# Layer norm, attention and a routed expert layer: an expert's rows fetched in quarters and turned by VectorE instead of TensorE

### What does this kernel compute?

```python
# x: (8, 4096, 1024) f32, one batch element a core
xn = layernorm(x)                                # no scale, no shift
Q, K, V = xn @ Wq.T + bq, xn @ Wk.T + bk, xn @ Wv.T + bv
attn = softmax(Q @ K.T / 32) @ V                 # full 4096 x 4096 scores
chosen = argmax(xn @ gate_w.T, axis=-1)          # one of 8 experts for a row
ffn = xn + (xn @ expert_w[chosen].T)             # 1024 x 1024 each
out = x + attn + ffn
```

### What does the change do?

- An expert tile's rows are no longer one indirect DMA of 128 whole rows (2 KB each) but four of 128 quarter rows (512 B each), into seven rotating places. Partition `32q + i` of piece `g` holds quarter `q` of row `32g + i`, so that VectorE's transpose in squares of 32x32 gives the turned rows; the expert weights' order of rows is permuted to match on the host.
- VectorE turns the four pieces in its step `c` of the T job, behind the running maximum of step `c + 20`. TensorE's transposes and ScalarE's copy of a T job are gone. The places of T, H0 and H1 stay.
- Block 8's maxima and its row sums are computed on VectorE, as those of blocks 9 to 15 already were.
- The route (sorting rows by expert) starts 4 steps earlier and is cut in 17 parts; the logits' last units come earlier.
- The end: the two halves of the last block's base are waited for one by one, the last store is cut in two, and the output adds that are still owed go out before the last scatter.

```diff
-MB = 9
+MB = 8
+SLOTS = 7
 LEAD = 20
 NX = 39
-R0 = 106
-C0 = R0 + 19
+R0 = 102
+C0 = 125
 SKIP = 65536.0
-ROUTE_AT = {R0 + s: k for k, s in enumerate((0, 3, 4, 5, 6, 7, 8, 9, 10, 11, 12, 15))}
+ROUTE_AT = {R0 + s: k for k, s in enumerate((0, 1, 3, 4, 5, 7, 8, 9, 10, 11, 12, 13,
+                                         14, 15, 16, 18, 19))}
 G0 = -2
 
 
-    return min(4 * NT, min(8, (c + LEAD) // 2) + max(0, c - G0) * 9 // 8)
+    return min(4 * NT, min(8, (c + LEAD) // 2) + max(0, c - G0) * 6 // 5)
+PIECES = ((0, 0, 512), (0, 512, 512), (1, 0, 512), (1, 512, 256), (1, 768, 256))
...
-    xg = at("xg", [128, D], BF16, ZB + 16384)
+    xq = [at(f"xq{k}", [128, 256], BF16, o) for k, o in enumerate(
+        [ZB + 16384 + 512 * k for k in range(4)] + [SB + 1280, SB + 3040, SB])]
+    perm4 = [at("perm4a", [128, 96], U32, SB + 3552),
+             at("perm4b", [128, 60], U32, SB + 512)]
...
-                q, h = divmod(n, 2)
+            sy.dma_start(fin[:, 0:D], out_h[S - 256:S - 128, :]).then_inc(ld_fin[0], 16)
+            sy.dma_start(fin[:, D:2 * D], out_h[S - 128:S, :]).then_inc(ld_fin[1], 16)
+            for n, (q, o, w) in enumerate(PIECES):
                 sy.wait_ge(v_fin, n + 1)
-                sy.dma_start(out_h[S - 256 + q * 128:S - 128 + q * 128,
-                                   h * 512:(h + 1) * 512],
-                             fin[:, n * 512:(n + 1) * 512]).then_inc(st_fin, 16)
-            sy.wait_ge(st_fin, 64)
+                sy.dma_start(out_h[S - 256 + q * 128:S - 128 + q * 128, o:o + w],
+                             fin[:, q * D + o:q * D + o + w]).then_inc(st_fin, 16)
+            sy.wait_ge(st_fin, 16 * len(PIECES))
 
...
                 ).then_inc(ld_w[h], 16)
 
-            def gather_x(n):
-                if n >= 1:
-                    g.wait_ge(t_xT, n)
+            xnb4 = s_xnb.rearrange("r (a f) -> (r a) f", a=4)
+
+            def gather_q(q):
+                if q >= SLOTS:
+                    g.wait_ge(v_xT, (q - SLOTS) // 4 + 1)
+                idx = perm4[0][:, q:q + 1] if q < 96 else perm4[1][:, q - 96:q - 95]
                 g.indirect_dma_start(
-                    xg[:], None, s_xnb, bass.IndirectOffsetOnAxis(perm[:, n:n + 1], 0)
-                ).then_inc(ld_xg, 16)
+                    xq[q % SLOTS][:], None, xnb4, bass.IndirectOffsetOnAxis(idx, 0)
+                ).then_inc(ld_xq[q % SLOTS], 16)
 
...
                 for h in (2 * c - 1, 2 * c):
-                    if h in T_AT and T_AT[h] + 1 < NX:
-                        gather_x(T_AT[h] + 1)
+                    if h in T_AT:
+                        for q in range(SLOTS + 4 * T_AT[h],
+                                       min(SLOTS + 4 * T_AT[h] + 4, 4 * NX)):
+                            gather_q(q)
                     if h in H0_AT and H0_AT[h] + 1 < NX:
                         gather_w(H0_AT[h] + 1, 0)
...
                     cast_w(n)
-                if c == R0 + 16:
+                if c == R0 + 18:
                     g.wait_ge(v_perm, 1)
+                    g.wait_ge(t_inv, 1)
+                    g.wait_ge(cw, 16 * 32)
+                    gather_w(0, 0)
+                    gather_w(0, 1)
+                if c == R0 + 20:
                     for p in range(4):
                         g.wait_ge(st_xnb[p], 16 * 8)
                     g.wait_ge(ld_z, 32)
-                    gather_x(0)
                     g.wait_ge(v_perm, 2)
-                    g.wait_ge(cw, 16 * 32)
-                    gather_w(0, 0)
-                    gather_w(0, 1)
+                    for q in range(SLOTS):
+                        gather_q(q)
                     base_stored(NT - 1)
                 if c % 16 == 0 and 16 <= c < NP:
                     owed += [(c // 16 - 1, 0), (c // 16 - 1, 1)]
-                if owed and (scattered in (0, NX) or (c == issued + 2 and scattered < NX - 2)):
+                due = int(bool(owed) and (scattered in (0, NX) or (
+                    c == issued + 2 and scattered < NX - 1)))
+                if due and scattered == NX - 2:
+                    due = len(owed)
+                for _ in range(due):
                     b, q = owed.pop(0)
                     base_stored(2 * b + q)
                     all_scattered()
...
-                    v.wait_ge(t_l, min(b, 9))
+                if b < MB or b == NB:
+                    v.wait_ge(t_l, min(b, MB))
                     v.reciprocal(linv[:], pM[:, 0:2]).then_inc(v_l, 1)
                     return
-                v.wait_ge(v_accf, b - BD)
+                v.wait_ge(v_accf, b - BD) if b > BD else v.wait_ge(p_fold, BD)
                 across(acc[:, 0:256], Alu.add)
                 v.reciprocal(M4[0:32, :], M4[0:32, :])
...
                     v.tensor_scalar(w3[:, :, 1], et, P2, 1.0, op0=Alu.add, op1=Alu.add)
                     v.drain()
                     v.sem_inc(v_perm, 1)
+                if k == 15:
+                    v.wait_ge(t_inv, 1)
+                    v.tensor_copy(t39[:, 0:78], pE[:, 0:78])
+                    v.drain()
+                    v.tensor_scalar(dm, hi, 0.0, SP1, op0=Alu.is_equal, op1=Alu.mult)
+                    v.scalar_tensor_tensor(lo, hi, 128.0, lo, op0=Alu.mult, op1=Alu.add)
+                    v.drain()
+                    v.scalar_tensor_tensor(lo, lo, -128.0, dm, op0=Alu.add, op1=Alu.add)
+                    v.drain()
+                    v.tensor_copy(perm[:], lo)
+                if k == 16:
+                    p4 = cpr[:, 0:156].rearrange("p (n g) -> p n g", g=4)
+                    for g in range(4):
+                        for q in range(4):
+                            v.tensor_copy(p4[32 * q:32 * q + 32, :, g],
+                                          lo[32 * g:32 * g + 32, :])
+                    v.drain()
+                    for half4, cols in zip(perm4, (slice(0, 96), slice(96, 156))):
+                        v.tensor_scalar(half4[:], cpr[:, cols], 4.0, A128, op0=Alu.mult,
+                                        op1=Alu.add)
+                    v.drain()
+                    v.sem_inc(v_perm, 1)
+
+            xT4 = xgT[:].rearrange("p (c g t) -> p g c t", c=8, g=4)
+
+            def turn_x(n):
+
+                if n >= 1:
+                    v.wait_ge(t_H, 2 * n)
+                for k in range(4):
+                    q = 4 * n + k
+                    v.wait_ge(ld_xq[q % SLOTS], 16 * (q // SLOTS + 1))
+                    op = v.transpose(xT4[:, k],
+                                     xq[q % SLOTS][:].rearrange("p (c i) -> p c i", c=8))
+                op.then_inc(v_xT, 1)
 
...
                 if G % 8 == 0:
-                    v.wait_ge(t_l if G <= 64 else v_l, G // 8)
+                    v.wait_ge(v_l, G // 8)
                     v.tensor_tensor(acc[:], P0, P1, op=Alu.add).then_inc(v_sum, 1)
...
                     sub(SUB_AT[c])
+                for h in (2 * c, 2 * c + 1):
+                    if h in T_AT:
+                        turn_x(T_AT[h])
                 G = (c + 3) // 2
                 if c % 2 == 1 and 8 * BD <= G < FIN // 2 and G % 8 > 1:
                     psum(G)
 
-            v.wait_ge(ld_fin, 32)
-            for n in range(4):
-                q, h = divmod(n, 2)
-                v.wait_ge(t_fin, max(n, 1))
-                if n == 0:
-                    v.wait_ge(v_l, NB)
-                v.scalar_tensor_tensor(fin[:, n * 512:(n + 1) * 512],
-                                       pO[q][:, h * 512:(h + 1) * 512], linv[:, q:q + 1],
-                                       fin[:, n * 512:(n + 1) * 512],
+            v.wait_ge(v_l, NB)
+            for n, (q, o, w) in enumerate(PIECES):
+                v.wait_ge(t_fin, (1, 1, 2, 3, 3)[n])
+                v.wait_ge(ld_fin[q], 16)
+                f = fin[:, q * D + o:q * D + o + w]
+                v.scalar_tensor_tensor(f, pO[q][:, o:o + w], linv[:, q:q + 1], f,
                                        op0=Alu.mult, op1=Alu.add).then_inc(v_fin, 1)
 
         @blk.scalar
...
-            def evict_x(n):
-                a.wait_ge(t_xT, n + 1)
-                if n >= 1:
-                    a.wait_ge(t_H, 2 * n)
-                a.copy(xgT[:], pEb[:]).then_inc(a_xT, 1)
-
...
-            def turn_xg(n):
-                t.wait_ge(ld_xg, 16 * (n + 1))
-                t.wait_ge(a_y, 2 * n) if n else t.wait_ge(v_perm, 1)
-                for dc in range(8):
-                    tr = t.transpose(pEb[:, dc * 128:(dc + 1) * 128],
-                                     xg[:, dc * 128:(dc + 1) * 128], identb[:])
-                tr.then_inc(t_xT, 1)
-
             def expert(n, h):
                 t.wait_ge(ld_w[h], 16 * (n + 1))
-                t.wait_ge(a_xT, n + 1) if h == 0 else t.wait_ge(a_y, 2 * n + 1)
+                if h == 0:
+                    t.wait_ge(v_xT, n + 1)
+                    if n >= 1:
+                        t.wait_ge(a_y, 2 * n)
+                else:
+                    t.wait_ge(a_y, 2 * n + 1)
                 for dc in range(8):
```

(68 more changed lines are left out.)

### Where does the old version spend its time?

How to read it: one execution, slowest core, us unless ns; L and a number is a source line. 1 busy time by engine, 2 the same in 40 slices (tenths; PEclk the granted TensorE clock), 3 DMA queues, 4 the chain that set the end, 5 groups by cost and what they waited for, 6 DMA issues and landing times.

```text
span 1356.8 us, 24530 instructions; the slowest of 8 cores (1352.3 to 1356.9 us)
## 1 busy us (share of the span) xinstructions
PE 1322.0 (97%) x8612; PEld 819.1 (60%) x8750; DVE 879.6 (65%) x1378; ACT 572.7 (42%) x767; POOL 437.2 (32%) x395
## 2 busy tenths in 40 slices
PE   6999999999999999999999999999999999999997
PEld 2455444467666666666666666666666666666653
DVE  3798688767787887878878643645454444545363
ACT  4666243434443444444443243434343343434342
POOL 1011000002543545435452424333432433333431
PEclk9999999999999999999999999999999999999999
DMA  9998668852487767677562244474646465663546
GB/s 213 282 258 182 165 194 222 250 186 79 109 158 169 136 138 169 122 183 127 140 142 36 74 75 100 98 146 80 138 73 139 79 141 86 124 133 63 79 66 129
DMA packets 59051, 185.99 MB, mean 137 GB/s; under 512 B 15569, under 2 KB 15953, under 8 KB 56338
## 3 DMA queue, kind: packets, MB, share of 16 engines
q0 software_dynamic: 28768, 86.29, 39.0%
q1 hardware_dynamic: 25984, 83.40, 18.8%
q10 hardware_dynamic: 4178, 14.72, 3.1%
HBM read 202.70 MB, written 87.29 MB: 214 GB/s over the span
## 4 chain that ended last, share of the span: by engine, by line
PE 91%; DMA 3%; DVE 2%; issue 1%; ACT 1%; DVEq 1%; ACTq 0%; POOL 0%; SPq 0%; POOLq 0%
PE pS L1260 30%; PE pO L1277 30%; PE pE L1328 9%; PE pO L1241 5%; PE pO L1159 4%; PE pS L1241 3%; PE pS L1159 2%; PE pO L1217 2%; PE pO L1260 1%; PE pE L1320 1%; DMA Wv<-wvT 1%; DMA xin<-x 1%; DMA fin<-out 1%; PE pS L1217 1%; PE pE L1150 1%
## 5 line engine op out<-in xcount | busy, mean ns | idle before, releaser
L1277 PE MATMUL pO<-V,ring 128*128 128x512 bf16 x1917 | 462.0, 379 | 8.3 <-ACT stag L1096 2.5
L1260 PE MATMUL pS<-Qb,xnT 128*128 128x256 bf16 x3840 | 458.3, 273 | 0.2 <-DVE run L701 0.2
L1260 PEld LDWEIGHTS pS<-Qb,xnT 128*128 128x128 bf16 x3840 | 374.9, 98 | 90.5 <-issue 0.4
L701 DVE TENSOR_TENSOR run<-run,pS 128x512 f32<-128x512 f32 x225 | 154.7, 688 | 321.8 <-ACT ring L1115 314.3
L1115 ACT COPY ring<-pS 128x512 f32<-128x512 f32 x240 | 140.4, 585 | 461.7 <-PE pS L1260 430.6
L1277 PEld LDWEIGHTS pO<-V,ring 128*128 128x128 bf16 x2016 | 195.6, 98 | 198.9 <-issue 6.5
L623 DVE SCALAR_TENSOR_TENSOR dump<-px,nmean,G 128x1024 uint8<-128x1024 f32 x192 | 252.6, 1316 | 26.0 <-DMA px<-x 6.4
L775 DVE TENSOR_TENSOR ring<-ring,pM 128x1024 f32<-128x1024 f32 x128 | 155.3, 1215 | 2.5 <-issue 2.4
L515 POOL DMA_INDIRECT We<-s_W,widx x78 | 86.2, 1105 | 214.4 <-PE pE L1328 144.3
L1127 ACT ACTIVATE ring<-ring,cst_s 128x1024 bf16<-128x1024 f32 x128 | 147.5, 1153 | 2.7 <-DVE ring L775 2.7
L1328 PE MATMUL pE<-We,xgT 128*128 128x512 bf16 x604 | 143.1, 379 | 1.1
(11 more groups left out here) (159 smaller groups left out, 1001.5 us busy)
## 6 DMA issues: line engine op xcount, KB each, us to landing
px<-x SPq DMA_DIRECT2D x64, 512.0 KB, 5.6
xin<-x SPq DMA_DIRECT2D x32, 512.0 KB, 6.5
s_W<-ewp POOLq DMA_DIRECT2D x32, 512.0 KB, 8.8
out<-px SPq DMA_DIRECT2D x32, 512.0 KB, 6.8
out<-stag POOLq DMA_DIRECT2D x30, 512.0 KB, 7.1
s_xnb<-xnb SPq DMA_DIRECT2D x32, 256.0 KB, 5.5
s_Q<-Qst ACTq DMA_DIRECT2D x14, 512.0 KB, 7.3
Qb<-s_Q ACTq DMA_DIRECT2D x14, 512.0 KB, 4.0
```

The costliest lines, as they stand in the source:

```text
L701: v.tensor_tensor(rn, rn, ps, op=Alu.max).then_inc(v_max, 1)
L1260: mm = t.matmul(out, xnT4[:, 2 * k + kt, dc, :], rows[:, dc, :], start=(dc == 0), stop=(dc == 7))
L1277: mm = t.matmul(pO[q][:, h * 512:(h + 1) * 512], ptile(c, kt, q), V3[:, 2 * k + kt, h * 512:(h + 1) * 512], start=(k + kt == 0), stop=(k = ...
```

### How long did it take before?

| | before |
|---|---|
| time, median of 3 | 1358.72 us (1358.34 to 1359.02) |
| profiled execution: time | 1358.46 us |
| its span, slowest core | 1356.8 us (8 cores: 1352.3 to 1356.9) |
| TensorE matmul busy | 1322.0 us, 97% |
| VectorE busy | 879.6 us, 65% |
| ScalarE busy | 572.7 us, 42% |
| GpSimd busy | 437.2 us, 32% |
| granted TensorE clock | 0.9 or more of full speed in each of 40 slices |
| chain of work that ended last | TensorE 91%, DMA 3%, VectorE 2% |
| T jobs on TensorE (L1320) | 312 transposes, 219 ns each, no idle time before them |
| VectorE from 1090 to 1327 us | 116.3 of 237 us busy |
| GpSimd from 1090 to 1327 us | 87.5 of 237 us busy |
| last matmul of the program | begins at about 1347 us |

### Faster or slower?

The kernel now needs 5.3% more time.

| | before | after |
|---|---|---|
| time, median | 1358.87 us (1358.34 to 1362.84, 4 runs) | 1433.05 us (1426.92 to 1471.83, 4 runs) |
| ratio | | 1.053, 95% interval 1.0515 to 1.0544 |
| span, cores 0 to 3 / 4 to 7 (median) | 1354.8 / 1354.6 us | 1419.5 / 1395.2 us |
| mean granted TensorE clock, cores 0 to 3 / 4 to 7 | 0.999 / 1.000 | 0.984 / 0.989 |

The other three after the change (1426.92, 1431.03 and 1435.07 us) have their median at 1431.0 us, and all show the gap between the two dies. The direction was forecast, the size was not: 1431.0 us lies 49 us above the upper end of the range.

The account below looks back on a forecast made before the run. The prediction took TensorE to bound the kernel, with matmuls for 97% of the span. Its sum was 1358.7 - 17.2 - 1 + 24 + 5 = 1370 us, with a range of 1348 to 1382 us.

Parts of the forecast that it names:

- the place of the turn: VectorE's turn stands behind the same step's running maximum, so for even-half tiles all of it lies between TensorE and H0.
- Sixteen even tiles at 1.5 us: Tiles 5 to 9, 15 to 19, 25 to 29 and 35: each turn delays H0 by 1.5 us, 24 us lost.
- The other side of the prediction: VectorE's bf16 pieces overlap, some 0.2 us each; even tiles lose at most 0.7 us; about 1352 us; chance of faster 0.27.
- 5 us for tiles at a block's edge: A few tiles where VectorE also does a block's maxima, row sums or first subtraction ahead of the turn: 5 us lost.
- GpSimd has room for the 117 further issues: On GpSimd, the further gather issues were taken to fit, with no time for them in the sum.
- 39 x 0.44 = 17.2 us from the transposes: On TensorE, each T job delays what follows by 0.44 us, so removing 39 of them gives back 17.2 us.
- about 1 us from block 8: Block 8's transposes and row sums, moved to VectorE, give back about 1 us.

### Why was the prediction wrong in size?

The measured change is +72 us (1358.9 to 1431.0 us, ratio 1.053), the forecast was +11 us (1370 us). Two causes make the kernel slower: TensorE waits for VectorE's turn, which stands too late in VectorE's order (48 us), and the four gathers a tile, GpSimd's indirect DMAs for an expert tile's rows, make TensorE's signals late on one die (34 us). The first was forecast but undersized, the second was not forecast, and the net gain came out at half of the forecast. Either cause by itself puts the kernel above the range, which ended at 1382 us: 1397.1 us with the late turn alone, 1385.4 us with four gathers alone.

The versions behind these numbers that fetch whole rows and turn them on VectorE leave out the right arrangement of the rows for the experts, at the same amount of work. So they price the costs, but none of them could take the kernel's place.

**Main cause, forecast in kind: the place of the turn, 48 us.** The prediction said that VectorE's turn stands behind the running maximum of the same step, which itself needs that step's scores, so that for a tile whose T is an even half all of the turn lies between TensorE and the experts' matmuls. With one gather a tile and the turn in the change's place the kernel took 1397.1 us; with the turn at the start of VectorE's step and nothing else different, 1349.0 us. TensorE's idle time before the experts fell from 41.5 us to 3.2 us between these two.

- *Sixteen even tiles at 1.5 us.* Right as the price of a turn: the four transposes take 1.42 us together, and with one gather a tile eleven of the sixteen show 1.42 to 1.44 us of idle time. The other five show 1.7 to 4.9 us, as something else stood ahead of the turn as well. At 1.43 us for each of the sixteen it is 23 us, against 24 forecast. The other side of the prediction, some 0.2 us for each piece, did not come: one transpose of 128 x 256 bf16 takes 403 ns, not much less than the 460 ns of f32 written to PSUM. The Trainium skill, "Vector Engine (DVE) Microarchitecture Reference", section 3.8, gives the transpose as one element per cycle per lane; by that rule smaller elements turn no faster, and the trace nearly agrees (403 ns against 460, with another place of the result).
- *5 us for tiles at a block's edge.* This term was mis-sized: it is 41.5 - 23 = 18.5 us. The five even tiles just named are 8 us of it; there the turn waits for the block's maxima, row sums or first subtraction as well, and single waits reach 4.2 and 4.9 us. The other 10.5 us lie on six tiles outside the sixteen: the first one, four odd ones (one of them 3.3 us) and one near the end (3.6 us).
- *A full clock throughout.* The sum had no term for the clock. After the longer of these waits TensorE was granted about half of it: in the changed kernel, after 4.1 idle us, the 8 matmuls of an H0 took 3.23 us for 1.73. With one gather a tile and the turn behind the maximum, four such groups of matmuls were slow on core 3 (behind 3.3 to 4.9 us of waiting), with the turn at the start of the step one was; three more at 1.5 us make about 4.5 us. Some 0.16 us of each wait lies under the tail of the matmul before it and isn't counted as idle, about 3 us for twenty more waits. Both are estimates from these rows. With the 38 us of idle time saved (41.5 - 3.2) they make 46 us of the 48; the rest was not looked for.

**The step that failed: "GpSimd has room for the 117 further issues", taken as free, 34 us.** There was room in GpSimd's busy time (39% in all after the change), but that was the wrong measure. With one gather a tile in place of four the changed kernel fell from 1431.0 to 1397.1 us. With four gathers of 32 whole rows in place of one of 128, on the version with the turn in its early place, it rose from 1349.0 to 1385.4 us. With three further gathers that nobody reads, on a version with TensorE's own transposes, it rose from 1361.6 us to 1372 to 1404. In all of these with four gathers, and in none with one (but for a single wait), signals of TensorE reach ScalarE and GpSimd late on the cores of one die; a copy that follows 1.98 us after the matmuls' start on the other die followed after 4.19 us. What hangs on the signals, the copy of the scores, the maximum, the turn, is late in turn. It is not the 512 rows of 512 B: 128 rows of 2 KB in four gathers do the same. The other die pays a smaller part: between the versions of 1349.0 and 1385.4 us it ended 7 us later, and TensorE waited there up to 6.3 us a core for the experts' weights, which GpSimd fetches in the same line; with one gather a tile it never waits for them. By which way a gather holds a signal up, whether by being issued, by its landing or by GpSimd's time for it, and why on one die only, no run shows; that stays open.

**The gain, 39 x 0.44 = 17.2 us from the transposes and about 1 us from block 8.** From the version with T on TensorE (1361.6 us) to the one with the turn on VectorE and neither cost (1349.0 us) it is 12.6 us. By the mean of the eight cores' spans it is 12.9 us (1357.4 to 1344.5). What is still lost there, 3.2 us of waits for the turn and about 1.5 us for one slow group of matmuls behind them, brings it to 17.6 us (an estimate), so that the term of 17.2 us was right and the forecast lacked only what stays of the waits. The term for block 8 had the wrong sign: block 8, the route and the end, put at 1 us of gain, cost 2.7 us together.

So the account: 1358.9, + 2.7 for the side parts, - 12.6 for the transposes, + 48.1 for the place, + 33.9 for the gathers, gives 1431.0 us. These are the differences of neighbouring versions, so that the sum closes by construction of the chain; that the gathers' cost is separate from the place is shown by two pairs: with the turn in its early place four gathers cost 36 us, with the turn in its late place 34.

### What carries over to other kernels?

When work moves from the engine that bounds the kernel to an idle one, its busy share doesn't matter, but what stands ahead of it in that engine's order: find the earliest point of the step at which the data are there, and put it ahead of anything that needs the bounding engine's latest result. Here that one move was worth 48 us, more than the change could ever give (17 us). And do not split an indirect DMA on GpSimd to suit a layout without measuring it alone: compare the dies, since a cost of this kind can show mostly on one of them and in no engine's busy time.

### What was not expected of the hardware?

- Four gathers of indirect rows for each tile in place of one (117 more over some 600 us) make TensorE's signals come late, in the tile shown by 2.2 us, on the cores of one die, 11 to 37 waits on each in the changed kernel, and cost 34 to 36 us, whether the rows are 512 B or 2 KB. It was cores 0 to 3 in three of the four kernels that have four gathers and cores 4 to 7 in one; they did not all run on the same chip, and whether the die goes with the kernel or with the chip isn't known.
- An issue of a gather holds GpSimd for nearly the same time whatever its size: 1.03 us for 128 rows of 2 KB, 0.99 us for 128 of 512 B, 0.91 us for 32 of 2 KB. Four small ones cost 3.5 to 4 times one large one there.
- A transpose of 128 x 256 bf16 on VectorE takes 403 ns, and four in a row 1.42 us; halving the element's size against f32 (460 ns, written to PSUM) brings little.
